# Four transformer layers on one core: the bf16 parts of q and k read from their bank, with TensorE subtracting each part there, and a feature map taken as a maximum

## The edit

In layers 0, 2 and 3 the bank itself holds what is left of q or k: an engine reads it with the bias added and rounds to a bf16 part, then TensorE adds minus that part to the bank by a matmul with the negated identity, and the next part is read. k is read by VectorE three times, q by ScalarE three times, and GpSimd has no share. The planned times of the steps around move with it: the normalisation and k start earlier by four to five slots. Layer 1 takes phi(u) as max(u + 1, exp(-relu(-u))): ScalarE makes two passes, and VectorE the maximum, for all eight batches, reading the bank. GpSimd keeps no part of the feature map.

The core of the diff:

```diff
+        lessb = sb("lessb", [P, P], BF16)
...
-        def dve_split_k(dve, L, b):
...
-            link(dve, L, dve.tensor_scalar(L.ks[:, 0, :], bk[:], L.bk[:, 0:1], None, ALU.add))
-            emptied(L, "k", dve.scalar_tensor_tensor(out=L.kr[:], in0=bk[:], scalar=L.bk[:, 0:1],
-                                                     in1=L.ks[:, 0, :], op0=ALU.add, op1=ALU.subtract))
-        def dve_split_k_rest(dve, L, b):
...
-            link(dve, L, dve.tensor_copy(L.ks[:, 1, :], L.kr[:]))
-            dve.tensor_tensor(L.ks[:, 2, :], L.kr[:], L.ks[:, 1, :], ALU.subtract).then_inc(L.ksplit.sem, 1)
-        def act_split_q(act, L, b):
...
-            act.activation(L.qf[:], bk[:], ACT.Identity, bias=L.bq[:, 0:1]).then_inc(L.q1.sem, 1)
-            emptied(L, "q", act.activation(L.qs[:, 0, :], bk[:], ACT.Identity, bias=L.bq[:, 0:1]))
-        def pool_split_q(pool, L, b):
...
-            pool.tensor_tensor(L.qf[:], L.qf[:], L.qs[:, 0, :], ALU.subtract).then_inc(s.sem, 1)
-            pool.tensor_copy(L.qs[:, 1, :], L.qf[:]).then_inc(s.sem, 1)
-            pool.tensor_tensor(L.qs[:, 2, :], L.qf[:], L.qs[:, 1, :], ALU.subtract).then_inc(s.sem, 1)
+        def pe_less(pe, L, b, t, i):
+            parts, split, less = (L.ks, L.ksplit, L.kless) if t == "k" else (L.qs, L.qsplit, L.qless)
...
+            pe.wait_ge(split.sem, split.at(b, i + 1))
+            pe.matmul(turns(L, t).bank[:], lessb[:], parts[:, i, :], start=False, stop=True,
+                      skip_group_check=True).then_inc(less.sem, 1)
+        def dve_split_k(dve, L, b, i):
...
+            ins = dve.tensor_scalar(L.ks[:, i, :], bk[:], L.bk[:, 0:1], None, ALU.add)
+        def act_split_q(act, L, b, i):
...
+            ins = act.activation(L.qs[:, i, :], bk[:], ACT.Identity, bias=L.bq[:, 0:1])
...
-                    (-48.0, "center", 0), (-44.0, "scale", 0), (-42.0, "norm", 0), (-41.3, "copy_norm", 0),
-                    (-40.0, "k", 0), (-39.2, "split_k", 0), (-37.6, "split_k_rest", 0),
-                    (-38.0, "q", 0), (-37.3, "split_q", 0), (-36.0, "v", 0), (-35.2, "add_v", 0)]
+                    (-52.0, "center", 0), (-48.5, "scale", 0), (-46.5, "norm", 0), (-45.8, "copy_norm", 0),
+                    (-44.5, "k", 0), (-43.8, "split_k", 0), (-42.3, "less_k", 0), (-42.2, "split_k", 1),
+                    (-40.9, "less_k", 1), (-40.8, "split_k", 2), (-39.4, "q", 0), (-38.7, "split_q", 0),
+                    (-37.6, "less_q", 0), (-37.5, "split_q", 1), (-36.4, "less_q", 1), (-36.3, "split_q", 2),
+                    (-35.2, "v", 0), (-34.4, "add_v", 0)]
...
-                    act.activation(L.relu[:, n % 2, :], bk[:], ACT.Relu)
-                    emptied(L, f"phi{n}", act.activation(L.neg[:, n % 2, :], bk[:], ACT.Relu, scale=-1.0))
-                    ready(act, L, b, f"phi{n}")
-                    act.activation(L.neg[:, n % 2, :], L.neg[:, n % 2, :], ACT.Exp,
+                    act.activation(L.under[:, n % 2, :], bk[:], ACT.Relu, scale=-1.0).then_inc(L.exp_ready.sem, 1)
+                    act.wait_ge(L.exp_ready.sem, L.exp_ready.at(b, 2 * n + 1))
+                    settle(act)
+                    act.activation(L.under[:, n % 2, :], L.under[:, n % 2, :], ACT.Exp,
                                    scale=-1.0).then_inc(L.exp_ready.sem, 1)
...
-                    pool.tensor_tensor(dst, L.relu[:, n % 2, :], L.neg[:, n % 2, :], ALU.add).then_inc(L.phi.sem, 1)
...
+                    bk = there(dve, L, b, f"phi{n}")
+                    dve.wait_ge(L.exp_ready.sem, L.exp_ready.at(b, 2 * n + 2))
+                    emptied(L, f"phi{n}", dve.scalar_tensor_tensor(
+                        out=L.kq[b.parity]["kq"[n // FT]][:, n % FT, :], in0=bk[:], scalar=1.0,
+                        in1=L.under[:, n % 2, :], op0=ALU.add, op1=ALU.max))
```

More of the change, by code:

```diff
@@ L27 @@
 LEAD3 = [(-3.0, "table", 0), (2.5, "first_in", 0), (3.0, "center", 0), (6.5, "scale", 0), (11.5, "norm", 0),
-         (12.2, "copy_norm", 0), (13.5, "k", 0), (14.3, "split_k", 0), (16.0, "split_k_rest", 0), (15.5, "q", 0),
-         (16.2, "split_q", 0), (17.5, "v", 0), (18.3, "add_v", 0)]
+         (12.2, "copy_norm", 0), (13.5, "k", 0), (14.2, "split_k", 0), (15.7, "less_k", 0), (15.8, "split_k", 1),
+         (17.1, "less_k", 1), (17.2, "split_k", 2), (18.6, "q", 0), (19.3, "split_q", 0),
+         (20.4, "less_q", 0), (20.5, "split_q", 1), (21.6, "less_q", 1), (21.7, "split_q", 2),
+         (22.8, "v", 0), (23.6, "add_v", 0)]
 LEAD3 += [(23.0 + 1.0 * i + at, what, i) for i in range(8) for at, what in ((0.0, "bias"), (0.9, "copy_bias"))]
@@ L292, in attention_plan @@
             s = lambda name, k, before=0: signal(name, n, k, before)
-            L.q1 = s("q_float", 1)
-            L.qsplit = s("q_split", 3, 1)
-            L.ksplit = s("k_split", 1)
+            L.qsplit, L.qless = s("q_split", NPART - 1), s("q_less", NPART - 1)
+            L.ksplit, L.kless = s("k_split", NPART - 1), s("k_less", NPART - 1)
             L.stored = s("parts_stored", 16 * (1 + NPART), 1)
@@ L305, in attention_plan @@
             L.po_free = s("attended_free", NG, 1)
-            L.started += [L.qsplit, L.stored, *L.spread, L.nmrow, L.st_full]
+            L.started += [L.stored, *L.spread, L.nmrow, L.st_full]
             L.init = [L.mx_free, L.st_free, L.p_free, L.po_free]
@@ L450, in dve_split_k_rest @@
-        def dve_split_k_rest(dve, L, b):
-            ready(dve, L, b, "k")
-            link(dve, L, dve.tensor_copy(L.ks[:, 1, :], L.kr[:]))
-            dve.tensor_tensor(L.ks[:, 2, :], L.kr[:], L.ks[:, 1, :], ALU.subtract).then_inc(L.ksplit.sem, 1)
-        def act_split_q(act, L, b):
[L456 to L462, removed]
-            act.activation(L.qf[:], bk[:], ACT.Identity, bias=L.bq[:, 0:1]).then_inc(L.q1.sem, 1)
-            act.wait_ge(L.stored.sem, L.stored.at(b, 0))
-            emptied(L, "q", act.activation(L.qs[:, 0, :], bk[:], ACT.Identity, bias=L.bq[:, 0:1]))
@@ L467, in pool_split_q @@
-        def pool_split_q(pool, L, b):
-            s = L.qsplit
-            pool.wait_ge(L.q1.sem, L.q1.at(b, 1))
-            ready(pool, L, b, "q")
-            pool.tensor_tensor(L.qf[:], L.qf[:], L.qs[:, 0, :], ALU.subtract).then_inc(s.sem, 1)
-            pool.wait_ge(s.sem, s.at(b, 1))
-            settle(pool)
-            pool.tensor_copy(L.qs[:, 1, :], L.qf[:]).then_inc(s.sem, 1)
-            pool.wait_ge(s.sem, s.at(b, 2))
-            pool.tensor_tensor(L.qs[:, 2, :], L.qf[:], L.qs[:, 1, :], ALU.subtract).then_inc(s.sem, 1)
+        def pe_less(pe, L, b, t, i):
+            parts, split, less = (L.ks, L.ksplit, L.kless) if t == "k" else (L.qs, L.qsplit, L.qless)
+            if b.index == 0 and t == "k" and i == 0:
+                pe.wait_ge(consts_cast, 5)
+            pe.wait_ge(split.sem, split.at(b, i + 1))
+            pe.matmul(turns(L, t).bank[:], lessb[:], parts[:, i, :], start=False, stop=True,
+                      skip_group_check=True).then_inc(less.sem, 1)
@@ new lines, in dve_split_k @@
+        def dve_split_k(dve, L, b, i):
+            if i == 0:
+                bk = there(dve, L, b, "k")
+                dve.wait_ge(L.stored.sem, L.stored.at(b, 0))
+                if L.follows and b.index == 0:
+                    settle(dve)
+                    dve.wait_ge(L.follows.stored.sem, L.follows.stored.at(LAST, L.stored.per_batch))
+            else:
+                bk = turns(L, "k").bank
+                dve.wait_ge(L.kless.sem, L.kless.at(b, i))
+            ins = dve.tensor_scalar(L.ks[:, i, :], bk[:], L.bk[:, 0:1], None, ALU.add)
+            if i < NPART - 1:
+                ins.then_inc(L.ksplit.sem, 1)
+            else:
+                emptied(L, "k", ins)
@@ new lines, in act_split_q @@
+        def act_split_q(act, L, b, i):
+            if i == 0:
+                bk = there(act, L, b, "q")
+                act.wait_ge(L.stored.sem, L.stored.at(b, 0))
+                if L.follows and b.index == 0:
+                    settle(act)
+                    act.wait_ge(L.follows.stored.sem, L.follows.stored.at(LAST, L.stored.per_batch))
+            else:
+                bk = turns(L, "q").bank
+                act.wait_ge(L.qless.sem, L.qless.at(b, i))
+            ins = act.activation(L.qs[:, i, :], bk[:], ACT.Identity, bias=L.bq[:, 0:1])
+            if i < NPART - 1:
+                ins.then_inc(L.qsplit.sem, 1)
+            else:
+                emptied(L, "q", ins)
@@ L493, in sp_expand @@
                 settle(sp)
-            sp.wait_ge(L.ksplit.sem, L.ksplit.at(b, 1))
+            ready(sp, L, b, "k")
+            settle(sp)
             sp.dma_start(L.kd.rearrange("j d h t -> (d h) j t"), L.ks[:]).then_inc(L.stored.sem, 16)
-            sp.wait_ge(L.qsplit.sem, L.qsplit.at(b, 3))
+            ready(sp, L, b, "q")
+            settle(sp)
             for i in range(NPART):
@@ L707, in pe_step @@
                 pe_project(pe, L, b, what)
+            elif what in ("less_k", "less_q"):
+                pe_less(pe, L, b, what[-1], i)
```

(88 more changed lines are left out.)

6 lines of the change are left out of this document (removed).

## The computation

```python
for layer in (0, 1, 2, 3):
    xn = layernorm(x)
    x = x + attention[layer](xn) + ffn[layer](xn)

# layers 0, 2, 3
q = xn @ Wq + bq; k = xn @ Wk + bk; v = xn @ Wv + bv
p = softmax(mask_or_bias(einsum('bhqd,bhkd->bhqk', q, k) * scale))
a = einsum('bhqk,bhkd->bhqd', p, v) @ Wo + bo

# layer 1
phi = lambda u: elu(u) + 1.0          # u + 1 above 0, exp(u) below
q = phi(xn @ W_Q.T); k = phi(xn @ W_K.T); v = xn @ W_V.T
S = gamma * S + outer(k_t, v_t); z = gamma * z + k_t
y_t = (S.T @ q_t) / (z @ q_t + 1e-6)
```

## Baseline

| | |
|---|---|
| time, median of 3 | 2519.98 us (2515.23 to 2521.29) |
| the profiled execution | 2533.41 us, span 2531.6 us |
| TensorE matmul busy | 2226.8 us (88%) |
| VectorE busy | 1540.6 us (61%) |
| ScalarE busy | 1287.0 us (51%) |
| GpSimd busy | 549.5 us (22%) |

### One profiled run, no edit

One profiled execution on the slowest core, in us unless ns is written; L12 is line 12 of the kernel. 1 busy time (PEld: TensorE's weight loads), 2 busy tenths in 40 slices (PEclk: granted clock), 3 DMA queues, 4 the chain that ended last, 5 costly groups with the idle time before them and its releaser, 6 DMA issues. The chain is left out here.

```text
span 2531.6 us, 45889 instructions
## 1 busy us (share of the span) xinstructions
PE 2226.8 (88%) x15686; PEld 1379.0 (54%) x15686; DVE 1540.6 (61%) x4335; ACT 1287.0 (51%) x2449; POOL 549.5 (22%) x575
## 2 busy tenths in 40 slices
PE   5899999999994799998985888888888999899998
PEld 3555554899982566777972444444443433344333
DVE  5788887111114777765334766666666777787773
ACT  3555556554544344341333555555543666656665
POOL 3344443000005566641002111111001000111100
PEclk8999999999997899999995999999998999999999
DMA  4222222687862111102652111111131011111110
GB/s 131 97 90 86 76 96 92 186 229 224 228 197 78 29 27 30 28 16 75 186 155 62 56 57 57 57 57 52 47 90 61 31 59 62 58 57 52 44 42 13
DMA packets 142983, 213.05 MB, mean 84 GB/s; under 512 B 23416, under 2 KB 96016, under 8 KB 142752
## 3 DMA queue, kind: packets, MB, share of 16 engines
q1 hardware_dynamic: 130544, 187.68, 24.5%
q0 software_dynamic: 10240, 20.99, 2.8%
q10 hardware_dynamic: 1968, 1.44, 0.2%
HBM read 157.98 MB, written 50.89 MB: 83 GB/s over the span
## 5 line engine op out<-in xcount | busy, mean ns | idle before, releaser
L630 ACT ACTIVATE arena<-bank 128x512 f32<-128x512 f32 x1152 | 668.2, 599 | 540.2 <-PE bank L620 332.3
L556 DVE TENSOR_REDUCE arena<-bank 128x1 f32<-128x512 f32 (+4 forms) x1216 | 719.3, 614 | 339.6 <-PE bank L545 213.6
L539 PE MATMUL bank<-arena 125*128 125x512 bf16 (+3 forms) x1536 | 466.3, 341 | 30.2 <-DVE arena L556 15.2
L609 PE MATMUL bank<-arena 128*128 128x512 bf16 (+3 forms) x1536 | 447.9, 333 | 37.2 <-DMA arena<-arena 26.9
L645 PE MATMUL bank<-arena 128*32 128x512 f32 (+3 forms) x3072 | 327.3, 509 | 0.8 <-ACT arena L630 0.7
L609 PEld LDWEIGHTS bank<-arena 128*128 128x128 bf16 x1536 | 140.1, 100 | 291.1 <-ACT arena L630 168.4
L962 POOL DMA_INDIRECT back_rows<-sorted_out,back_now x160 | 159.7, 998 | 500.7 <-PE bank L620 221.9
L539 PEld LDWEIGHTS bank<-arena 125*128 125x128 bf16 x1536 | 143.2, 100 | 192.5 <-DVE arena L556 91.9
L1245 ACT ACTIVATE arena<-bank,arena 128x256 f32<-128x256 f32 x316 | 130.4, 471 | 144.7 <-PE bank L1295 144.7
L1066 PE MATMUL bank<-arena 128*128 128x128 f32 x1632 | 198.6, 275 | 0.3 <-ACT arena L1245 0.3
L1390 DVE TENSOR_TENSOR arena<-bank,arena 128x256 f32<-128x256 f32 x79 | 33.6, 425 | 266.7 <-PE bank L1066 266.7
(11 more groups left out here) (271 smaller groups left out, 3483.5 us busy)
## 6 DMA issues: line engine op xcount, KB each, us to landing
arena<-k_parts SPq DMA_DIRECT2D x96, 288.0 KB
arena<-q_parts SPq DMA_DIRECT2D x96, 288.0 KB
arena<-in_L_ffn_w SPq DMA_DIRECT2D x79, 320.0 KB, 3.6
arena<-in_L_ffn_w SPq DMA_DIRECT2D x79, 258.0 KB, 2.8
arena<-sorted_in SPq DMA_DIRECT2D x102, 128.0 KB, 2.8
sorted_out<-arena SPq DMA_DIRECT2D x102, 128.0 KB, 3.5
arena<-in_L_ffn_w SPq DMA_DIRECT2D x23, 512.0 KB, 3.9
k_parts<-arena SPq DMA_DIRECT2D x24, 384.0 KB
```

Of the source, the lines that this page charges most:

```text
L539: ins = pe.matmul(mx[:, k * w:(k + 1) * w], Qx[0:KMAX, h, q * P:(q + 1) * P], Kx[0:KMAX, h, 0:w], start=(k == 0 or not L.causal), stop=not ...
L556: ins = dve.reduce_max(L.mx[:, g % 2, q, heads[0]:heads[-1] + 1], mx[:, 0:w * len(heads) - far].rearrange("p (j k) -> p j k", k=w - far), ...
L609: ins = pe.matmul(st[:, c:c + w], Kx[:, h, kb * P:(kb + 1) * P], Qx[:, h, T - w:T], start=(c == 0), stop=not (L.causal or far), skip_group ...
L630: act.activation(L.probs[:, n % L.PR, 0:w], st[:, 0:w], ACT.Exp, scale=L.scale).then_inc(L.st_free.sem, 1)
```

## Timing with the edit

The edit hardly moved the run time (+0.50%).

| | before | after |
|---|---|---|
| time, median of 12 | 2523.08 us (2515.23 to 2535.55) | 2538.07 us (2531.11 to 2541.20) |
| ratio to before | | 1.0050, 95% interval 1.0032 to 1.0068 |
| the profiled execution | 2533.41 us, span 2531.6 us | 2539.06 us, span 2537.2 us |
| TensorE matmul busy | 2226.8 us | 2247.4 us |
| VectorE busy | 1540.6 us | 1524.6 us |

The change costs half a per cent, about 12.6 us by the ratio (0.0050 x 2523). The profiled execution of before is 10 us above the median of its runs and that of after within 1 us of its own, so the two spans differ by 5.6 us only. What one pair of traces says of single layers has to be read with that in mind.

A forecast was written before the change was run, and what follows sets the result against it. The prediction took TensorE as the nearest limit in the softmax layers, busy 278.2 of 300 us in a first-layer stretch. It summed 24 - 12 - 7 + 3 = 8 us on 2520, predicting 2528 us, range 2503 to 2552.

The forecast's parts named there:

- slower as the likeliest side: Whole kernel: slower by over 0.3%, chance 0.44; within 0.3%, 0.27; faster by over 0.3%, 0.29.
- The term of TensorE, 24 us: Softmax layers: 96 new matmuls cost about 29 us of TensorE, some in idle time, so 24 us counted.
- The saved wait, 12 us: Softmax layers: of the projections' 15.4 us wait for VectorE's second pass over the bank, about 12 us is saved.
- VectorE's relief, 7 us: Softmax layers: three bank reads instead of four passes save VectorE near 18 us, perhaps 7 us reaching the end.
- Nothing for the layers' starts: Layer starts: GpSimd's three operations leave the series with q's store, a longer bank chain replaces them; nothing counted.
- Layer 1, 3 us slower: Second layer's feature map: VectorE gains 33 us of operations, mostly fitting; 3 us for TensorE waiting longer behind VectorE.

The follow-up runs named there:

- split alone: The changed kernel with layer 1's feature map put back as in the kernel before; 2544.56 us, ratio 1.0072 to the kernel before.
- moved start: The changed kernel with the second batch's normalisation, k, q and v in layer 0 moved among the first batch's score maxima; 2537.46 us, ratio 1.0039 to the kernel before.

## Review

### Why the prediction was right in its sum and wrong in three of its steps

The forecast was 2528 us for a kernel at 2520, 8 us slower, in a range from 2503 to 2552, with slower as the likeliest side. Measured were 2538.07 us against 2523.08, a ratio of 1.0050, or 12.6 us. The sign and the range held; the sum was 24 - 12 - 7 + 3, and two of its four terms came out with the other sign. The layers' starts, put at nothing, cost time. That the sum still came within 5 us is in part luck: its errors went both ways.

**The cause.** The bf16 parts of q and k in the softmax layers cost the time: with that part of the change alone the kernel took 2544.56 us, 1.0072 of before (1.0045 to 1.0098), about 18 us more. The runs show two parts of it. The first is TensorE's time for the 96 subtracting matmuls. With each cut to 16 of 512 columns the kernel fell from 1.0050 to 1.0016 (0.9999 to 1.0033); with each given a second, useless one it rose to 1.0105 (1.0076 to 1.0135). The two runs lie 22 us apart and their intervals don't touch. TensorE is busy over 90% of a steady batch in layers 0 and 3 (48.0 of 50.2 us and 68.0 of 74.3 us), and more than half of what is put into its line comes out at the end: the doubled kernel has about 40 us more of matmuls in it than the narrow one (21 us added there, and 21 x 496/512 left out here, an estimate from the columns) for those 22 us.

The second part is the rest of the chain through the bank: the passes, the hand-overs and the new order of the steps, less what VectorE saves. With the matmuls cut to 16 columns and the feature map changed the kernel took 2533.18 us; with the feature map alone changed, beside it, 2523.82 us. These 9.4 us, or 7.6 by the ratios of 1.0016 and 0.9986, are left when the columns are nearly gone.

**The term of TensorE, 24 us, was of the right kind.** It took 0.30 us for each of 96 matmuls from the score matmuls of mixed widths. A matmul of 512 columns was busy 0.417 us but follows the last by 0.22 us in steady work, 21 us for all. Cutting the columns gave back 8.6 us and doubling them cost 14 us, so 24 us was too much for the columns alone.

**The saved wait, 12 us, was the first step that failed.** It read the 15.4 us that the projections waited for VectorE's second pass and held that new waits would not replace them. They did. Before, TensorE was idle 19.6 us ahead of the projections of q and k; ahead of v, in the profile of the kernel before:

```profile
L434 PE MATMUL bank<-arena,xnT 128*128 128x128 f32 x192 | 30.6, 307 | 5.9 <-ACT arena L465 5.4
```

With these 5.9 us that is 25.5 together. In the changed kernel they are 6.2 and 10.3 us, and 18.7 us ahead of the new matmuls: 35.2 us. The bank now goes to TensorE and back twice more for each of q and k, and in this kernel's list TensorE's next step stands behind each. The start of layer 0 shows one such chain without other work between; TensorE of the changed kernel:

```profile
12.22 2.08 PE L437 MATMUL bank<-xnT,arena 128*128 128x512 f32 x2 [0.91 <-DMA arena<-in_L_attn_bo]
15.30 0.59 PE L447 MATMUL bank<-arena,lessb 128*128 128x512 bf16 x1 [1.00 <-DVE arena L460]
16.73 0.61 PE L447 MATMUL bank<-arena,lessb 128*128 128x512 bf16 x1 [0.85 <-DVE arena L460]
18.18 2.08 PE L437 MATMUL bank<-xnT,arena 128*128 128x512 f32 x2 [0.84 <-DVE arena L460]
21.09 0.61 PE L447 MATMUL bank<-arena,lessb 128*128 128x512 bf16 x1 [0.83 <-ACT arena L476]
22.48 0.61 PE L447 MATMUL bank<-arena,lessb 128*128 128x512 bf16 x1 [0.78 <-ACT arena L476]
23.86 2.08 PE L434 MATMUL bank<-arena,xnT 128*128 128x128 f32 x8 [0.78 <-ACT arena L476]
```

and VectorE's passes between them:

```profile
14.40 0.75 DVE L460 TENSOR_SCALAR arena<-bank,arena 128x512 bf16<-128x512 f32 x1 [4.32 <-issue]
15.92 0.75 DVE L460 TENSOR_SCALAR arena<-bank,arena 128x512 bf16<-128x512 f32 x1 [0.77 <-PE bank L447]
17.38 0.75 DVE L460 TENSOR_SCALAR arena<-bank,arena 128x512 bf16<-128x512 f32 x1 [0.70 <-PE bank L447]
```

One part costs 1.43 us from one subtraction to the next (16.73 - 15.30): the matmul, 0.6 us here where the median of the 96 is 0.389 us, and the pass with the hand-over, 0.85 us in which TensorE is idle. The q projection follows the k projection by 6.0 us here and by 3.7 us before. In the steady batches other matmuls fill most of the gap, but not all: TensorE is idle 18.7 us ahead of all 96 new matmuls, where 0.8 us each would be 77.

**VectorE's relief, 7 us, was about right as a wait.** Three passes over k were 53.7 us busy; the four of before were 71.2 us (two over the bank, 17.8 and 18.0, then 10.0 and 25.4). The score maxima waited 15.2 us for VectorE and then 9.2 us. What that was worth at the end was not measured by itself.

**Nothing for the layers' starts was another step that failed.** The prediction held that GpSimd's three operations leave the series ahead of q's store and that the longer chain through the bank takes their place. For the first batch that is so: q's store is issued at 23.9 us, and was at 23.4. But the second batch's chain stands ahead of the first maxima, and it grew too: from its k projection to the first maximum it takes 13.4 us (31.48 to 44.84) and took 9.0 us (29.36 to 38.40). The first score of layer 0, before and after:

```profile
57.29 0.61 PE L609 MATMUL bank<-arena 128*128 128x512 bf16 x1 [1.53 <-DMA arena<-arena]
```

```profile
64.81 0.61 PE L615 MATMUL bank<-arena 128*128 128x512 bf16 x1 [3.96 <-DMA arena<-arena]
```

With 16 columns the first maximum starts at 42.2 us, so of the 6.4 us that it comes later (44.8 instead of 38.4) 3.8 us remain without the columns' time. Layer 2 starts the same way. Its first projection and its first score, before and after:

```profile
1340.42 2.04 PE L437 MATMUL bank<-xnT,arena 128*128 128x512 f32 x2 [0.82 <-ACT xnT L424]
...
1387.51 0.61 PE L609 MATMUL bank<-arena 128*128 128x512 bf16 x1 [2.12 <-DMA arena<-arena]
```

```profile
1345.13 2.05 PE L437 MATMUL bank<-xnT,arena 128*128 128x512 f32 x2 [0.77 <-ACT xnT L424]
...
1396.70 0.63 PE L615 MATMUL bank<-arena 128*128 128x512 bf16 x1
```

That is 47.1 us and then 51.6 us. Three traces with the old split (before twice, and the feature map alone) and three with the new one at full width (changed, split alone, moved start) agree on where the loss lies, each a single execution:

| | old split | new split |
|---|---|---|
| layer 0, eighth batch's first score at | 404.7 to 406.8 us | 409.9 to 413.4 us |
| of that, from the second batch's first score | 300.1 to 300.3 us | 299.0 to 299.1 us |
| layer 2, first projection to first score | 44.4 to 47.5 us | 51.5 to 54.1 us |
| layer 2, first score to the eighth batch's | 455.4 to 468.6 us | 448.9 to 454.5 us |
| layer 3, first score to the eighth batch's | 515.7 to 520.4 us | 522.8 to 524.2 us |

The starts of layers 0 and 2 lose about 6 us each and the batches of layer 3 another 6; the batches of layer 0 lose nothing and those of layer 2 are shorter. Moving the second batch's chain behind the first maxima made them 4.0 us earlier but the first score only 0.45 us, and the kernel 1.0039 (1.0022 to 1.0056), no clear gain: the maxima then share TensorE with the chain.

**Layer 1, 3 us slower, was the third failed step.** With the feature map alone changed the kernel took 2523.82 us against 2528.92, 0.9986 (0.9972 to 1.0000): 3.5 us less, if anything. The prediction added 33 us of work to VectorE and took nothing off. VectorE's busy time in layer 1's attention rose by 12.7 us only (285.1 to 297.8): with GpSimd's sums gone, three groups of its other operations were 8.1, 5.4 and 2.7 us shorter in that stretch, with the same shapes and counts.

**What stays open.** The split costs about 18 us: some 9 to 14 by its columns, and some 8 to 9 left when they are nearly gone. The rest agrees with the 9.7 us by which those waits grew (35.2 - 25.5). But no run took the hand-overs away alone, and none moved the planned times of the steps with the old split kept, so how the rest divides between hand-overs and the new order is not shown; the intervals are several us wide.

### What to carry to other kernels

Moving element-wise work to TensorE as an exact subtraction in its bank is cheap per instruction, but each one is a hand-over in both directions: count the pass, the matmul and the idle time between, and set them against the wait that is to be saved. Where TensorE is the fullest engine, price a new matmul by the distance between starts in the timeline (0.22 us here for 512 columns, 0.417 us by the busy row); here over half of it came out at the end. Look at a layer's start by itself: a chain that steady batches mostly hide stands there in full, here for both of the first two batches of layer 0. When an engine leaves a stage, look for its neighbours' operations that become shorter as well as for the ones that are added.

### What the runs showed of the hardware

VectorE's operations with two operands in SBUF were longer while GpSimd had the feature map's sums. The same scalar_tensor_tensor of 130 columns in layer 1, in the kernel before and, one line each, with the feature map changed alone; then the weighting of the fetched rows in the same two:

```profile
L1919 DVE SCALAR_TENSOR_TENSOR arena<-arena 128x130 f32<-128x130 f32 x64 | 30.8, 481 | 2.3
...
L994 DVE SCALAR_TENSOR_TENSOR x<-back_rows,gates,x 128x128 f32<-128x128 f32 x128 | 40.2, 386 | 9.6 <-DMA back_rows<-sorted_out,back_now 9.3 <-DVE arena L1833 0.3
```

```profile
L1916 DVE SCALAR_TENSOR_TENSOR arena<-arena 128x130 f32<-128x130 f32 x64 | 22.7, 354 | 2.3
...
L994 DVE SCALAR_TENSOR_TENSOR x<-back_rows,gates,x 128x128 f32<-128x128 f32 x128 | 34.8, 345 | 7.2 <-DMA back_rows<-sorted_out,back_now 6.7 <-DVE arena L1829 0.3 <-issue 0.2
```

481 against 354 ns and 386 against 345 ns, 8.1 and 5.4 us in all, with the same shapes and counts. In the kernel before, the last pass over k, also on two arena operands, took from 691 to 1,533 ns for one shape: 691 to 693 ns in the four cases that no operation of GpSimd overlapped, and 978 to 1,533 ns in 19 of the 20 that its passes over q did. Operations with an operand in a bank didn't move: the 128x512 product of layer 1 took 683 ns in both. The Trainium skill ("SBUF — State Buffer", section "SBUF: two separate sides") says that GpSimd and VectorE take turns at a shared port pair, and that a VectorE operation with two SBUF inputs is held up by a GpSimd operation that reads SBUF. By that rule, these rows agree: the two shown have two SBUF inputs and moved, and the product with a bank among its inputs did not. Not every such operation moves: layer 1's 128x384 product of two arena operands took 556 and then 549 ns.

The pass over a bank into bf16 took 0.746 us on VectorE and 0.691 us on ScalarE for 128x512, and at the start of layer 0, with no other work between, the hand-over from a matmul through a pass to the next matmul left TensorE idle 0.78 to 1.00 us, the pass included.
